# The decays of GpSimd's scan units: from PSUM to two places in SBUF, in a Mamba language-model tower

**Trace summary.** How to read it: one execution, slowest core, us unless ns; L and a number is a source line. 1 busy time by engine, 2 the same in 40 slices (tenths; PEclk the granted TensorE clock), 3 DMA queues, 4 the chain that set the end, 5 groups by cost and what they waited for, 6 DMA issues and landing times.

```text
span 1245.2 us, 13347 instructions
## 1 busy us (share of the span) xinstructions
PE 1002.9 (81%) x4502; PEld 678.8 (55%) x4502; DVE 1005.5 (81%) x1145; ACT 639.2 (51%) x1033; POOL 886.3 (71%) x418
## 2 busy tenths in 40 slices
PE   6566996897699779859967996797675688989998
PEld 6334554655464565537545654654463665666554
DVE  1767898999999999999899999989999966454231
ACT  2357575467556655755675565557543421323332
POOL 2358989888998988899898989989998823111000
PEclk9966988898799689879977997998686689999999
DMA  8013444444544444444444454454575300000011
GB/s 236 0 61 128 138 143 165 138 145 144 172 135 142 156 157 153 131 162 142 154 155 145 137 182 140 138 167 137 173 256 178 127 1 1 1 1 1 1 34 34
DMA packets 85631, 149.73 MB, mean 120 GB/s; under 512 B 11873, under 2 KB 17719, under 8 KB 85145
## 3 DMA queue, kind: packets, MB, share of 16 engines
q1 hardware_dynamic: 85180, 148.37, 36.2%
q10 hardware_dynamic: 384, 0.52, 0.1%
HBM read 146.24 MB, written 2.62 MB: 120 GB/s over the span
## 4 chain that ended last, share of the span: by engine, by line
PE 52%; DVE 17%; issue 8%; POOL 7%; ACT 5%; DMA 3%; SPq 0%; POOLq 0%; DVEq 0%; ACTq 0%
PE psum L636 15%; PE psum L703 11%; DVE psum L1381 9%; PE psum L967 4%; PE psum L679 4%; DVE state L1388 4%; PE psum L644 3%; POOL state L538 3%; DMA b_bc<-bc_scratch 3%; PE psum L893 3%; POOL state L527 2%; PE psum L869 2%; PE psum L942 2%; DVE state L1381 2%; PE psum L856 2%
## 5 line engine op out<-in xcount | busy, mean ns | idle before, releaser
L527 POOL TENSOR_TENSOR state<-dtu,b_bc 128x1024 f32<-128x1024 f32 x256 | 597.6, 2357 | 71.3 <-PE psum L703 71.2
L703 PE MATMUL psum<-ident,state 128*128 128x128 f32 x2048 | 316.8, 313 | 183.7 <-DVE state L1388 172.3
L703 PEld LDWEIGHTS psum<-ident,state 128*128 128x128 f32 x2048 | 277.9, 163 | 278.1 <-DVE state L1388 155.6
L1078 ACT ACTIVATE psum<-dt,a_neg 128x512 f32<-128x512 f32 x512 | 332.5, 682 | 186.3 <-DVE state L1388 152.3
L1381 DVE TENSOR_TENSOR_SCAN psum<-psum,state 128x512 f32<-128x512 f32 x176 | 205.3, 1212 | 20.1 <-ACT psum L1078 16.5
L1381 DVE TENSOR_TENSOR_SCAN psum<-psum,carry,state 128x512 f32<-128x512 f32 x176 | 215.8, 1272 | 5.7 <-ACT psum L1078 4.7
L1388 DVE TENSOR_TENSOR state<-psum,c_bc 128x1024 f32<-128x1024 f32 x176 | 215.3, 1223 | 5.5
L636 PE MATMUL psum<-normT,fold_w 128*128 128x512 f32 x448 | 201.5, 592 | 0.2 <-ACT normT L1004 0.2
L538 POOL TENSOR_TENSOR state<-state,c_bc 128x1024 f32<-128x1024 f32 x80 | 188.4, 2356 | 13.7 <-issue 13.7
L636 PEld LDWEIGHTS psum<-normT,fold_w 128*128 128x128 f32 x448 | 80.6, 190 | 81.5 <-issue 81.5
L1381 DVE TENSOR_TENSOR_SCAN state<-psum,carry,state 128x512 f32<-128x512 f32 x80 | 98.0, 1267 | 6.0 <-ACT psum L1078 6.0
(11 more groups left out here) (128 smaller groups left out, 1121.8 us busy)
## 6 DMA issues: line engine op xcount, KB each, us to landing
b_bc<-bc_scratch SPq DMA_DIRECT2D x256, 256.0 KB, 3.6
c_bc<-bc_scratch SPq DMA_DIRECT2D x256, 256.0 KB, 3.7
w<-in_w SPq DMA_DIRECT2D x2, 1024.0 KB, 8.0
out<-resid SPq DMA_DIRECT2D x8, 256.0 KB, 2.1
conv_bc<-in_f_conv_w SPq DMA_DIRECT2D x1, 1024.0 KB, 8.6
conv_bc<-in_b_conv_w SPq DMA_DIRECT2D x1, 1024.0 KB, 12.0
proj_w<-in_proj_w SPq DMA_DIRECT2D x1, 635.2 KB
ids<-in_ids SPq DMA_DIRECT2D x1, 512.0 KB
```

What stands on the lines that cost most here:

```text
L527: pool.tensor_tensor(state[:, n % RING, :, :], dtu_s[slot_of(c)][:, 2 * pair:2 * pair + 2, :], b_bc[:, r, :].unsqueeze(1).to_broadcast([P, ...
L703: mm = pe.matmul(y_block(t, m2), state[:, n % RING, m2, t * P:(t + 1) * P], ident[:, :], is_transpose=True, start=(opens and t % 2 == 0 an ...
L1078: act.activation(banks[:, m2, :], dt_s[slot_of(c)][:, m, :], ACT.Exp, scale=a_neg[:, d, q, m:m + 1]).then_inc(decay_ready, 1)
```

**Old kernel.**

| what | before |
|---|---|
| time, median | 1244.44 us |
| profiled execution, its own time | 1246.95 us |
| its span | 1245.2 us |
| PE (TensorE) busy | 1002.9 us, 81% |
| DVE (VectorE) busy | 1005.5 us, 81% |
| ACT (ScalarE) busy | 639.2 us, 51% |
| POOL (GpSimd) busy | 886.3 us, 71% |
| chain that ended last | PE 52%, DVE 17%, issue 8%, POOL 7%, ACT 5%, DMA 3% |

**Computes.**

```python
dA = jnp.exp(dt[..., None] * A)                        # decay, one per channel and state
dBu = dt[..., None] * Bm[:, :, None, :] * u[..., None] # drive

def step(h, ins):
    dA_t, dBu_t, C_t = ins
    h = dA_t * h + dBu_t
    y = jnp.einsum('bdn,bn->bd', h, C_t)
    return (h, y)
```

**Modification.** The decays of the units that GpSimd weighs go to a new SBUF tile, `pool_decay`, with two places; the two PSUM slots are taken in turn by the units that VectorE weighs. The slot of a unit is free when the unit two before it in the same list (GpSimd's or VectorE's) has been scanned or weighed. The carries are copied in a new order, and the waits for them count by it. The scans of GpSimd's units still write to `state`; they read their decay from SBUF.

```diff
+def slot_before(n):
+    units = POOL_UNITS if on_pool(n) else DVE_UNITS
+    r = units.index(n)
+    return units[r - 2] if r >= 2 else None
+
+def carry_order():
+    order = []
+    for n in range(UNITS * NCH):
+        if n >= 2 and on_pool(n - 2) and opens_pass((n - 2) // UNITS):
+            order.append(n - 2)
+        before = slot_before(n)
+        if not on_pool(n) and before is not None and opens_pass(before // UNITS):
+            order.append(before)
+    return order
+
+CARRIED_RANK = {n: r + 1 for r, n in enumerate(carry_order())}
...
+        pool_decay = sb("pool_decay", [P, 2, 2, CHUNK], where=mamba)
...
-        def slot_banks(n):
-            return psum[:, 2 + 2 * (n % 2):4 + 2 * (n % 2), :]
+        def decay_place(n):
+            r = (WEIGHED_RANK[n] - 1) % 2
+            return pool_decay[:, r, :, :] if on_pool(n) else psum[:, 2 + 2 * r:4 + 2 * r, :]
...
             def weigh_here(n):
...
-                if opens_pass(c):
-                    pool.wait_ge(carried, carries_before(c, i) + 1)
+                if opens_pass(n // UNITS):
+                    pool.wait_ge(carried, CARRIED_RANK[n])
...
+            def copy_carry(n):
+                c, i = divmod(n, UNITS)
+                p, end = i // NST, CHUNK - 1 if CHUNKS[c][1] == 0 else 0
+                h = state[:, n % RING, :, :] if on_pool(n) else decay_place(n)
+                act.copy(carry[:, i % NST, 2 * p:2 * p + 2], h[:, :, end]).then_inc(carried, 1)
+
             def decays(c, i):
                 n, q, pair = unit(c, i), i % NST, i // NST
                 d = CHUNKS[c][1]
-                banks = slot_banks(n)
-                if n >= 2:
-                    c2, i2 = divmod(n - 2, UNITS)
-                    if on_pool(n - 2):
-                        act.wait_ge(scanned, 2 * (n - 1))
-                    else:
-                        wait_weighed(act, n - 2)
-                    if opens_pass(c2):
...
+                if n >= 2 and on_pool(n - 2) and opens_pass((n - 2) // UNITS):
+                    act.wait_ge(scanned, 2 * (n - 1))
+                    copy_carry(n - 2)
+                before = slot_before(n)
+                if before is not None:
+                    if on_pool(n):
+                        act.wait_ge(scanned, 2 * (before + 1))
                     else:
+                        act.wait_ge(weighed, WEIGHED_RANK[before])
+                        if opens_pass(before // UNITS):
+                            copy_carry(before)
+                            act.wait_ge(carried, CARRIED_RANK[before])
+                place = decay_place(n)
                 for m2 in range(2):
                     m = 2 * pair + m2
-                    act.activation(banks[:, m2, :], dt_s[slot_of(c)][:, m, :], ACT.Exp,
+                    act.activation(place[:, m2, :], dt_s[slot_of(c)][:, m, :], ACT.Exp,
                                    scale=a_neg[:, d, q, m:m + 1]).then_inc(decay_ready, 1)
...
-                a, h = slot_banks(n)[:, m2, :], state[:, n % RING, m2, :]
+                a, h = decay_place(n)[:, m2, :], state[:, n % RING, m2, :]
...
-                dve.tensor_tensor(state[:, n % RING, :, :], slot_banks(n), c_bc[:, r, :].unsqueeze(1).to_broadcast([P, 2, CHUNK]),
+                dve.tensor_tensor(state[:, n % RING, :, :], decay_place(n), c_bc[:, r, :].unsqueeze(1).to_broadcast([P, 2, CHUNK]),
...
                     if not opens_pass(c):
-                        dve.wait_ge(carried, carries_before(c, i) + 1)
+                        dve.wait_ge(carried, CARRIED_RANK[unit(c - 1, i)])
```

More of the change, by code:

```diff
@@ L78, in slot_of @@
     return c % 2
-def carries_before(c, i):
-    return UNITS * (c // CHUNKS_PER_SEQ) + i
 def unit(c, i):
@@ L532, in weigh_here @@
                 r, h = n % C_RING, state[:, n % RING, :, :]
-                c, i = divmod(n, UNITS)
                 pool.wait_ge(scanned, 2 * (n + 1))
-                if opens_pass(c):
-                    pool.wait_ge(carried, carries_before(c, i) + 1)
+                if opens_pass(n // UNITS):
+                    pool.wait_ge(carried, CARRIED_RANK[n])
                 pool.wait_ge(c_loaded[r], 16 * (n // C_RING + 1))
@@ L1063, in decays @@
                 d = CHUNKS[c][1]
-                banks = slot_banks(n)
-                if n >= 2:
-                    c2, i2 = divmod(n - 2, UNITS)
-                    if on_pool(n - 2):
-                        act.wait_ge(scanned, 2 * (n - 1))
-                    else:
-                        wait_weighed(act, n - 2)
-                    if opens_pass(c2):
[L1072 to L1075, removed]
+                if n >= 2 and on_pool(n - 2) and opens_pass((n - 2) // UNITS):
[5 more added lines that the diff above has]
+                        act.wait_ge(scanned, 2 * (before + 1))
+                    else:
+                        act.wait_ge(weighed, WEIGHED_RANK[before])
[3 more added lines that the diff above has]
+                place = decay_place(n)
                 for m2 in range(2):
                     m = 2 * pair + m2
-                    act.activation(banks[:, m2, :], dt_s[slot_of(c)][:, m, :], ACT.Exp,
+                    act.activation(place[:, m2, :], dt_s[slot_of(c)][:, m, :], ACT.Exp,
                                    scale=a_neg[:, d, q, m:m + 1]).then_inc(decay_ready, 1)
```

**Effect.** The edit cost 11.9% of the run time.

The change makes the kernel slower: 1399.15 us (median of four runs, 1394.57 to 1402.19) against 1248.49 us for the kernel before on the same chip (four runs), a ratio of 1.119 with a 95% interval of 1.1135 to 1.1246. That is 150.7 us more. The profiled execution took 1394.57 us, with a span of 1392.8 us; the one of before took 1246.95 us, with a span of 1245.2 us.

What follows compares the result with a forecast made beforehand. VectorE was taken to set the pace, with GpSimd nearly full. Scans taking turns with multiplies add 210 us, less 20 us of ScalarE waits: 1244 + 190 = 1434 us, predicted as 1430 us, range 1222 to 1500 us.

Steps and rivals of the forecast that it cites:

- both outcomes: In the scan loop: scans and multiplies take turns (1434 us), or overlap as now and only ScalarE waits shrink (1224 us).
- the price of the scans: On VectorE, 160 scans with both long operands in SBUF take turns with GpSimd's multiplies, adding 210 us.
- the second bound: On VectorE, the second scan of each pair waits for a whole GpSimd multiply: 260 us.
- The gain from ScalarE's lead: Before VectorE's scans, ScalarE up to three units ahead instead of two removes some 20 of 32.7 us of waits.
- GpSimd's own bound: On GpSimd, taking turns loses 191.1 us against 85.0 us of idle time, moving the end by at least 106 us.

**Why the prediction was right, and where a step of it was off.**

The forecast was 1430 us, slower by 190 us; the kernel took 1399.15 us, slower by 150.7 us. That lies inside the range, but the range of 1222 to 1500 us took in both outcomes, so the range alone says little. What counts is that a slower kernel was forecast, with a chance of 0.75, and for the reason that the runs show.

**What decided it, the price of the scans, held.** The forecast was that the 160 scans that now read both operands from SBUF must take turns with GpSimd's multiplies, for about 210 us on VectorE. The main cause of the measured outcome is just that: these scans went from 1.2 us to 2.4 us each, 186.7 us in all, on the engine that sets the pace. With only the place of the decays moved, and ScalarE's order left as it was, the kernel took 1398.24 us, the whole loss. With GpSimd's multiplies replaced by memsets in the changed kernel, the scans fell back to 1.21 and 1.27 us and the time to 1243.49 us, no different from the kernel before with the same memsets (1246.57 us).

The Trainium skill, page "SBUF — State Buffer", section "SBUF: two separate sides", says that VectorE and GpSimd share one pair of SBUF ports as an exclusive lock, held for a whole instruction, which a VectorE operation with two SBUF inputs takes, against a GpSimd operation that reads SBUF. The traces agree: whole instructions alternate (each of the 115 scans of over 1.4 us ends 1.08 or 1.09 us after the end of a multiply, each of the 97 multiplies of over 2.8 us ends 2.1 to 2.2 us after the end of a scan), and memsets, which read nothing, do not hold up the scans. The same page of the Trainium skill, section "Who interferes with whom", says that with at most one SBUF input, outside the 2-port perf modes, VectorE does not contend with GpSimd; the kernel before agrees, with its 512 scans at 1.2 us beside multiplies at 2.36 us.

**The size was 23 us too high, because fewer scans met a multiply than forecast.** The prediction took 210 us, between two bounds: 174 us (each scan waits half a multiply) and 260 us (the second scan of a pair waits a whole one), both with a multiply under way 92% of the time. Measured were 186.7 us. The form of the second bound was right: each unit has two scans in a row, and of the 80 second ones 57 last 2.0 to 2.1 us longer than in the kernel before, and the other 23, which found no multiply under way when they began, last no longer. But 57 of 80 is 71% and not 92%, so a second scan waits 1.47 us on average in place of 2.17 us; a first scan waits 0.86 us in place of 1.08 us. GpSimd has gaps: it waited 113.0 us for free ring slots in the change, 71.3 us before, and where it stands still a pair of scans takes 2.33 us.

**The gain from ScalarE's lead was the step that failed.** The prediction expected 20 us of VectorE's 32.7 us of waits for ScalarE to go because ScalarE may stand further ahead. In the change 18.0 us of them did go (14.7 us are left), but the lead is not the reason; that the number came out near is luck. With only the place of the decays changed and no further lead, the waits were 17.7 us. With the lead and with memsets for GpSimd's multiplies, they were 32.4 us, against 35.4 us in the kernel before with the same memsets, and the time did not move. So the waits shrank where VectorE got slower, with the lead or without it. That points to VectorE's own pace, which lets ScalarE catch up, though no run shows this by itself. The lead is spent, in part at least, in front of the `silu` of the next chunk, which needs TensorE's projection: between the two kernels with memsets ScalarE's wait there grew from 28.1 to 78.1 us, and in the stretch that was read closely the decays behind it came no earlier.

**A term was missing.** VectorE's other waits also shrank as it slowed. The wait of its gating multiply (`zT`) for TensorE's sum over the states went from 10.9 us to nothing, both in the change and with the place alone. In the kernel before its row, which ends with the idle time and what ended it, was

```profile
L1396 DVE TENSOR_TENSOR zT<-psum,zT 128x1024 f32<-128x1024 f32 x16 | 19.4, 1214 | 10.9 <-PE psum L703 10.9
```

In all, VectorE's idle time fell by 35.4 us where the prediction had taken off 20 us. Of the 190 us expected, 23 us on the scans and 15 us of idle time fall away. That leaves about 151 us, near the 150.7 us between the medians; the profiled spans differ by 147.6 us.

**GpSimd's own bound was not the one that ended last.** The prediction set a floor of 106 us, 191.1 us lost to the scans less 85.0 us of idle time. That took each scan to shut GpSimd out for its whole length, and this part was wrong. GpSimd's multiplies lengthened by 87.1 us only, since many scans fell into its gaps: 97 of its 336 multiplies were held up, by about 0.92 us each (3.27 us in place of 2.35 us in the stretch read closely), and the others were not. So the 106 us were no floor, and that the kernel lost more than that does not bear them out. VectorE bore the larger share, and it was the pace-setter.

**What to carry to other kernels.**

Before moving an operand of VectorE from PSUM to SBUF, count how many tensors that instruction will then read from SBUF, and look at what GpSimd does at that time: two on one side and a reading GpSimd on the other cost 1.2 us per 1.2 us scan here. Such a wait stands inside the length of the instruction, so compare the mean time of the same operation between two traces, not only the idle columns. And before paying for more lead of an engine, look at what else is in its queue: a lead can be lost where the next instruction waits for another engine, as ScalarE's `silu` did here.

**What the runs showed of the hardware that was not expected.**

A scan costs the same from SBUF as from PSUM when nothing contends: at the shortest 1191 ns from SBUF in the change, 1195 ns from PSUM before, both writing to `state`.

With GpSimd's multiplies into `state` replaced by memsets in the changed kernel, a memset of 128x1024 (0.95 us) ran beside a two-SBUF scan at full speed, though its writes go to the same tile that the scan reads and writes. Only two of the 160 scans lasted over 1.29 us there. They are the only two that met one of the 16 multiplies that GpSimd still has (`dtu<-dt,u`, which reads SBUF):

```profile
529.12 2.36 POOL L545 TENSOR_TENSOR dtu<-dt,u 128x1024 f32<-128x1024 f32 x1
531.03 1.53 DVE L1412 TENSOR_TENSOR_SCAN state<-pool_decay,carry,state 128x512 f32<-128x512 f32 x1
...
643.22 2.36 POOL L545 TENSOR_TENSOR dtu<-dt,u 128x1024 f32<-128x1024 f32 x1
645.17 1.48 DVE L1412 TENSOR_TENSOR_SCAN state<-pool_decay,state 128x512 f32<-128x512 f32 x1
```

Each of the two scans ends 1.1 us after the end of that multiply, as in the change. So in one and the same kernel a reading GpSimd instruction holds up the scan and a writing one does not.
